# Layer 1 of a four-layer graph network: six of 52 gathered columns come from one-hot products on TensorE

**Profile.** One profiled execution on the slowest core, in us unless ns is written; L12 is line 12 of the kernel. 1 busy time (PEld: TensorE's weight loads), 2 busy tenths in 40 slices (PEclk: granted clock), 3 DMA queues, 4 the chain that ended last, 5 costly groups with the idle time before them and its releaser, 6 DMA issues. The chain is left out here.

```text
span 9885.6 us, 48675 instructions
## 1 busy us (share of the span) xinstructions
PE 2007.4 (20%) x8728; PEld 878.9 (9%) x8728; DVE 5146.5 (52%) x8673; ACT 1243.5 (13%) x2838; POOL 7280.7 (74%) x7519
## 2 busy tenths in 40 slices
PE   3300000000000000002000000000004888888882
PEld 2200000000000000002000000000003322222220
DVE  9805211112111111112366666666993999999994
ACT  0000000000000000000000000000362434444431
POOL 6777777776777777777777777777485777777775
PEclk9999999999999999998555555555555555555555
DMA  1351111111211222112133333333351122212121
GB/s 33 14 17 48 34 29 29 29 29 36 55 46 54 55 55 55 48 52 61 53 109 109 94 103 109 103 94 102 120 208 38 32 43 43 43 39 43 39 43 27
DMA packets 402956, 586.85 MB, mean 59 GB/s; under 512 B 225158, under 2 KB 336961, under 8 KB 382166
## 3 DMA queue, kind: packets, MB, share of 16 engines
q0 software_dynamic: 232160, 148.47, 10.7%
q1 hardware_dynamic: 110918, 354.04, 10.5%
q10 hardware_dynamic: 59824, 83.85, 3.4%
HBM read 348.70 MB, written 237.17 MB: 59 GB/s over the span
## 5 line engine op out<-in xcount | busy, mean ns | idle before, releaser
L576 POOL DMA_INDIRECT arena<-tab,arena x4992 | 4739.8, 949 | 1507.9 <-issue 1507.7
L576 POOL DMA_INDIRECT arena<-tab_src,arena x1664 | 1618.5, 973 | 502.3 <-issue 502.3
L1024 PE MATMUL psum<-w_mlp,arena 64*128 64x256 f32 x3328 | 1019.3, 711 | 0.0
L1315 DVE TENSOR_TENSOR arena<-arena,psum 128x1664 f32<-128x1664 f32 x32 | 60.4, 1887 | 1774.3 <-DMA arena<-tab,arena 1774.3
L1343 DVE TENSOR_TENSOR_SCAN arena<-psum,arena 128x52 f32<-128x52 f32 x2048 | 482.5, 307 | 383.0 <-DMA arena<-fill 371.6
L948 PE MATMUL psum<-arena,from_left 128*128 128x32 f32 x6 | 1.9, 411 | 2684.9 <-DVE arena L1075 2232.1
L775 ACT ACTIVATE psum<-cont 128x52 f32 (+1 forms) x64 | 13.9, 218 | 4105.0 <-DMA arena<-in_edge_attr 2148.1
L1246 DVE TENSOR_TENSOR arena<-arena 128x52 f32 x32 | 8.0, 251 | 997.2 <-DMA arena<-tab,arena 994.5
L1556 DVE TENSOR_TENSOR arena<-psum,arena 128x384 f32<-128x384 f32 (+1 forms) x864 | 501.9, 635 | 0.0
L1563 DVE TENSOR_REDUCE arena<-arena 128x192 f32<-128x1536 f32 (+1 forms) x288 | 484.4, 1682 | 0.0
L576 POOL DMA_INDIRECT fetched<-sums,node_idx_sb x392 | 378.4, 965 | 123.9 <-issue 118.2
(11 more groups left out here) (247 smaller groups left out, 4755.1 us busy)
## 6 DMA issues: line engine op xcount, KB each, us to landing
arena<-tab,arena POOLq DMA_INDIRECT x4992, 2.4
sums<-arena SPq DMA_DIRECT2D x96, 832.0 KB, 3.7
fill<-arena ACTq DMA_DIRECT2D x32, 1664.0 KB, 6.6
arena<-in_edge_attr SPq DMA_DIRECT2D x32, 1664.0 KB, 6.8
arena<-fill SPq DMA_DIRECT2D x32, 1664.0 KB, 7.9
message_logits<-arena SPq DMA_DIRECT2D x32, 1664.0 KB, 11.7
arena<-message_logits SPq DMA_DIRECT2D x32, 1664.0 KB, 7.6
sums<-arena ACTq DMA_DIRECT2D x32, 884.0 KB, 3.6
```

The lines of the kernel that those rows point to most:

```text
L576: pool.indirect_dma_start(out=to, out_offset=None, in_=table, in_offset=bass.IndirectOffsetOnAxis(ap=idx, axis=0)).then_inc(done, 16)
L1024: last = pe.matmul(to(half), l3_h[q][on, t * P:(t + 1) * P], w_mlp2[on, :], start=False, stop=True)
```

**Old kernel.**

- median of 3 runs: 9886.38 us
- profiled execution, its own time: 9887.44 us
- its span: 9885.6 us
- PE busy: 2007.4 us (20%)
- DVE busy: 5146.5 us (52%)
- ACT busy: 1243.5 us (13%)
- POOL busy: 7280.7 us (74%)

**Reference program.**

```python
edge_index = jnp.stack([src, dst])
h = jnp.maximum(_layernorm(x, axis=-1), 0.0)
x = x + _L1_gnn_ref(h, edge_index, edge_weight)

def _L1_gnn_ref(x, a, e):
    src = a[0]
    tgt = a[1]
    msgs = x[src] * e[:, None]
    out = jax.ops.segment_sum(msgs, tgt, num_segments=x.shape[0])
    return out
```

**Modification.** GpSimd gathers only the first 46 columns of a layer-1 block. For the other six, one block ahead: VectorE splits each source index into its group of 14 nodes (pick_block = index // 14, of which a partition holds 7) and the place in the group (pick_rest); ScalarE spreads pick_block over 128 columns; TensorE turns it with the identity, so that every partition has the block numbers of all 128 edges; VectorE compares them with the partition's own seven block numbers (one-hots, two columns of edges in an operation); TensorE multiplies, for each column, seven one-hots of 128 x 128 with seven pieces of h_sb of 128 x 448 and sums them in PSUM, all fp32; VectorE multiplies the 14 candidates of each edge with a mask of pick_rest and sums over the 14 into the row buffer. The load of a block's indices now waits for rows_free and not for gathered. Some semaphores of other layers are merged into two that count on.

```diff
+PICKS = 6
+DIRECT = T - PICKS
+HG = 14
+NHG = J // HG
+RING_P = 4
...
-                free = (L["rows_free"], b + 1) if L is L3 else (L["gathered"][s], turn * (16 * T))
+                free = (L["rows_free"], b + 1) if L is L3 or L is L1 else (L["gathered"][s], turn * (16 * T))
...
-                for t in range(T):
+                for t in range(DIRECT if n == 1 else T):
                     gather(rows[s][:, t, :], tab[n], idx[s][:, t:t + 1], done[t] if done else L["gathered"][s])
...
+            def spread_picks(b):
+
+                act.wait_ge(PICK["split_ready"], b + 1)
+                act.activation(pick_spread, bc(pick_block, [P, PICKS, P], 2), ACT.Copy).then_inc(PICK["spread"], 1)
...
+            def pick_broadcast(b):
+
+                pe.wait_ge(PICK["spread"], b + 1)
+                for x in range(PICKS):
+                    last = pe.matmul(pick_rows[:, x, :], pick_spread[:, x, :], ident[:, :], start=True, stop=True)
+                last.then_inc(PICK["rows_ready"], 1)
+
+            def pick_find(b, s, xs):
+
+                for x in xs:
+                    to = pick_found[(s * PICKS + x) % RING_P]
+                    pe.wait_ge(PICK["onehot_ready"], b * (PICKS // 2) + x // 2 + 1)
+                    pe.wait_ge(PICK["found_free"], b * PICKS + x + 1)
+                    for g in range(NHG):
+                        last = pe.matmul(to, pick_onehot[s][:, x, g, :], flat(h_sb[:, g * HG:(g + 1) * HG, :]),
+                                         start=g == 0, stop=g == NHG - 1)
+                    last.then_inc(PICK["found"], 1)
+
+            pe.wait_ge(S["x_ready"], NORMS[1] + LSTEPS)
+            pick_broadcast(0)
+            with pe.Fori(0, NPAIR - 1) as i:
+                for s in range(2):
+                    pick_find(2 * i + s, s, range(RING_P))
+                    pick_broadcast(2 * i + s + 1)
+                    pick_find(2 * i + s, s, range(RING_P, PICKS))
...
+            def split_picks(b, i, s):
+
+                v.wait_ge(L1["idx_loaded"][s], i * 16 + 16)
+                run(v.tensor_copy(pick_src, l1_idx[s][:, DIRECT:T]))
+                run(v.tensor_scalar(pick_block, pick_src, 1.0 / HG, 0.5 / HG - 0.5, ALU.mult, ALU.add))
+                run(v.tensor_scalar(pick_block, pick_block, float(3 << 22), None, ALU.add))
+                v.tensor_scalar(pick_block, pick_block, float(3 << 22), None, ALU.subtract).then_inc(PICK["split_ready"], 1)
+                v.wait_ge(PICK["split_ready"], b + 1)
+                run(v.scalar_tensor_tensor(pick_rest, pick_block, -float(HG), pick_src, ALU.mult, ALU.add))
+                run(v.tensor_tensor(pick_rest_is[s], bc(pick_rest, [P, PICKS, HG], 2), bc(iota_f[:, 0:HG], [P, PICKS, HG], 1),
+                                    ALU.is_equal))
+
+            def make_onehots(b, s):
+
+                v.wait_ge(PICK["rows_ready"], b + 1)
+                for x in range(0, PICKS, 2):
+                    v.tensor_tensor(pick_onehot[s][:, x:x + 2], bc(pick_rows[:, x:x + 2, :], [P, 2, NHG, P], 2),
+                                    pick_ids.unsqueeze(1).unsqueeze(3).to_broadcast([P, 2, NHG, P]), ALU.is_equal)\
+                     .then_inc(PICK["onehot_ready"], 1)
+
+            def take_found(b, s, xs):
+
+                for x in xs:
+                    found = pick_found[(s * PICKS + x) % RING_P].rearrange("p (h f) -> p h f", f=F)
+                    v.wait_ge(PICK["found"], b * PICKS + x + 1)
+                    v.tensor_tensor(pick_chosen[x % 2], found, bc(pick_rest_is[s][:, x, :], [P, HG, F], 2), ALU.mult)\
+                     .then_inc(PICK["found_free"], 1)
+                    v.wait_ge(PICK["found_free"], RING_P + b * PICKS + x + 1)
+                    ins = v.tensor_reduce(l1_rows[s][:, DIRECT + x, :], pick_chosen[x % 2].rearrange("p h f -> p f h"), AX.X, ALU.add)
+                if xs.stop == PICKS:
+                    run(ins)
+
+            def picks_ahead(b, i, s, more=True):
+
+                take_found(b, s, range(RING_P))
+                if more:
+                    split_picks(b + 1, i + s, 1 - s)
+                take_found(b, s, range(RING_P, PICKS - 1))
+                if more:
+                    make_onehots(b + 1, 1 - s)
+                take_found(b, s, range(PICKS - 1, PICKS))
+
+            def l1_block(i, s):
...
+                v.wait_ge(L1["gathered"][s], i * (16 * DIRECT) + 16 * DIRECT)
...
+            with dve.loop(NPAIR - 1, 2 * (bursts(F) + 6)) as i:
+                l1_block(i, 0)
+                picks_ahead(2 * i + 1, i, 1)
+                l1_block(i, 1)
+                picks_ahead(2 * i + 2, i + 1, 0)
```

More of the change, by code:

```diff
@@ L51 @@
 SF = 6
+PICKS = 6
[3 more added lines that the diff above has]
+RING_P = 4
+AT_R = 4
 PER_TURN = 2 * NG
@@ L63 @@
 assert EP >= N_EDGES + P and C % T == 0 and NB % RING == 0 and C % (2 * KB) == 0 and J % (2 * LT) == 0 and CUTS[-1] == T
+assert J % HG == 0 and HG * F <= 512 and PICKS % 2 == 0 and PICKS * P <= 1024
 assert all(len(cols) % 2 == 0 for cols in GROUPS) and NG == NPART * PG
@@ L229, in build @@
         l1_carry = take(F)
+        pick_src = take(PICKS)
+        pick_block = take(PICKS)
+        pick_rest = take(PICKS)
+        pick_spread = take(PICKS * P, PICKS, P)
+        pick_rest_is = [take(PICKS * HG, PICKS, HG) for _ in range(2)]
+        pick_onehot = [take(PICKS * NHG * P, PICKS, NHG, P) for _ in range(2)]
+        pick_chosen = [take(HG * F, HG, F) for _ in range(2)]
+        pick_ids = take(NHG)
+        pick_base = take(1)
         l1_zero = take(ZCH)
@@ L303, in build @@
         iota_near = bank[3][:, 0, 0:P]
+        pick_rows = flat(psum)[:, 4 * 512:4 * 512 + PICKS * P].rearrange("p (x e) -> p x e", e=P)
+        pick_found = [psum[:, n, 0:HG * F] for n in (1, 3, 6, 7)]
         def layer_sems(n, single, double=""):
@@ L314, in build @@
         order_known table_stored carry_done fix_fetched fix_ready fix_scattered nodes_fetched0 nodes_fetched1""".split()}
+        PICK = {n: sem("pick_" + n) for n in "split_ready spread rows_ready onehot_ready found found_free".split()}
         SORT = {n: sem("sort_" + n) for n in """targets_ready row_ready cursor_fetched place_ready placed order_loaded
         column_ready moved0 moved1 moved2 ef_turned ef_ready stored dve_step tick""".split()}
-        L0 = layer_sems(0, "target_scattered target_loaded first_fetched last_ready max_rows_ready diff_ready exp_done "
-                           "scale_ready")
+        L0 = layer_sems(0, "target_scattered target_loaded first_fetched diff_ready exp_done scale_ready")
         L1 = layer_sems(1, "target_zeroed", "edge_loaded near_ready")
-        L2 = layer_sems(2, "target_scattered row_fetched target_loaded target_used logits_ready dst_loaded diags_ready "
-                           "rows_ready diff_ready exp_ready ends_ready others_ready alpha_ready inputs_ready ones_ready "
+        L2 = layer_sems(2, "target_scattered row_fetched target_loaded target_used logits_ready dst_loaded "
+                           "diff_ready exp_ready alpha_ready inputs_ready ones_ready "
                            "msg_free scaled exp_done normed z_used goes_on_ready attn_near", "edge_loaded logits_stored near_ready")
@@ L782, in _ @@
                 act.dma_start(fill2_rows[:, s * ZCH:(s + 1) * ZCH], l1_zero).then_inc(L1["target_zeroed"], 16)
+                spread_picks(s)
             with act.Fori(1, NPAIR) as i:
@@ L786, in _ @@
                     act.dma_start(fill2_rows[:, bass.ds((2 * i + s) * ZCH, ZCH)], l1_zero).then_inc(L1["target_zeroed"], 16)
+                    spread_picks(2 * i + s)
             def normed(i):
@@ L817, in _ @@
             act.wait_ge(L2["msg_free"], 2)
-            act.wait_ge(L2["others_ready"], 1)
+            act.wait_ge(S["rows_ready"], 10)
             act.activation(l2_goes_on, bc(l2_cont[:, 0:T], [P, F, T], 1), ACT.Copy).then_inc(L2["goes_on_ready"], 1)
@@ L933, in _ @@
             last.then_inc(S["rows_ready"], 1)
[L935 to L939, removed]
+            pe.wait_ge(S["diag_ready"], 4)
+            pe.matmul(bank[1][:, 0, 0:P], ones[:, :], diag[:, 0, :], start=True, stop=True).then_inc(S["rows_ready"], 1)
+            pe.wait_ge(S["diag_ready"], 5)
+            pe.matmul(bank[2][:, 0, 0:P], ones[:, :], diag[:, 1, :], start=True, stop=True).then_inc(S["rows_ready"], 1)
+            pe.wait_ge(S["diag_ready"], 6)
             pe.matmul(bank[3][:, 0, 0:F + 1], diag[:, 3, :], l0_last[:, 0:F + 1], start=True, stop=True)\
@@ L966, in linear_pe @@
                         last.then_inc(LIN["done"][s], 1)
+            def pick_broadcast(b):
[19 more added lines that the diff above has]
+                    pick_find(2 * i + s, s, range(RING_P, PICKS))
+            for s in range(2):
+                pick_find(NB - 2 + s, s, range(RING_P))
+                if s == 0:
+                    pick_broadcast(NB - 1)
+                pick_find(NB - 2 + s, s, range(RING_P, PICKS))
             carry(L1["rows_free"], NB + 2, l1_carry)
```

(44 more changed lines are left out.)

**Estimate beforehand.** The prediction took GpSimd's gathers to bound layer 1 before and after: six fewer save 7.47 us a block, 239 us over 32 blocks, less some microseconds lost at the layer's start and to busier memory, giving 9651 us, range 9636 to 9690.

**Effect.** Faster: a run takes 2.4% less time than it did.

The changed kernel takes 9643.99 us (median of 4 runs, 9642.07 to 9648.04); the kernel before, measured beside it, took 9885.07 us. The ratio is 0.9757, with a 95% interval from 0.974 to 0.9774: 241 us or 2.4% faster.

A forecast was written before the change was run, and what follows sets the result against it.

The forecast's parts named there:

- GpSimd as the limit: Layer 1: gathers run back to back at 1.245 us; removing 6 of 52 saves 7.47 us a block, 239 us over 32.
- VectorE at about 25 us a block: Layer 1: one-hots about 6 us, products with sums about 7, index arithmetic about 2, plus today's 9.7; fits beside the gathers.
- TensorE at 37 us a block at 2.4 GHz: Layer 1: 42 fp32 products, broadcasts and a pause take 37 us, against 68 to 70 at 1.2 GHz; mostly 2.4 expected.
- The reason for the high clock: Layer 1's new products use all rows and columns, dense for 20 us and more, so mostly 2.4 GHz was expected.
- The other side: Layer 1: clock stays at 1.2 GHz, TensorE limits at about 70 us a block, kernel near 10045 us; slower given 0.11.
- Some microseconds lost at the layer's start and to busier memory: Layer 1: some microseconds lost at its start and to busier memory, taken off the 239 us gain.
- The allowance: The some microseconds expected lost at layer 1's start and to busier memory, included in the forecast of 9651 us.

**Why the prediction was right.**

The main cause: GpSimd issues the gathers of layer 1 one after another at 1.245 us each, and nothing else in that layer sets the time, before the change or after it. With all 52 gathers put back beside the one-hot products the kernel took 9885.55 us, the time of before (ratio 0.9998, interval 0.9988 to 1.0007); with 46 gathers and no products at all it took 9647.36 us, the time of the changed kernel (9643.99 us). The gain is the six gathers, all of it, and the work that replaced them is free. The prediction was 9651 us with a range of 9636 to 9690, and the time is 7 us below the point.

Step by step:

- **GpSimd as the limit: six gathers fewer are worth 7.47 us a block, 239 us in all.** Right. The gathers kept their pace to three digits (574.1 us for 461, against 638.9 us for 513 before), the block went from 64.95 to 57.47 us, and the last block of layer 1 starts 239.4 us earlier.
- **VectorE at about 25 us a block.** Right: in a stretch of 1000 us of layer 1 it was busy 443.7 us, which is 25.5 us a block. Of its parts the one-hots were 5.9 us, as forecast, the index arithmetic 1.1 us where 2 were forecast, and the six products with their sums 9.2 us where 7 were forecast. The sum over 14 candidates takes 911 ns, while the product on as many elements takes 618 ns and a sum of as many elements over features that lie side by side 611 ns. The candidates are read with a stride; that this is the reason was not tried. It did not matter: VectorE still waited 22 us a block.
- **TensorE at 37 us a block at 2.4 GHz, 68 to 70 us at 1.2 GHz, and mostly 2.4 GHz.** The sizes were right. The products of one block took 32.4 us and the broadcasts 2.7 us; with the 3.3 us of pause that stay when every product is done twice, that is 38.4 us. The clock is granted at 0.50 when a burst begins and at 1.00 for nearly the whole of it. The weight loads of the products, 0.75 us apart in a window at 0.50 and 0.375 us at 1.00, show both levels at work: 1.5 and 0.75 us for a product of 448 columns. The Trainium skill, "TensorE: Matmul & The Clock Gate", section "What's actually happening", says that the array's default is the throttled clock and that activity releases it; this trace agrees in layer 1, with 0.50 in the pause from 3240 to 3254 us and 1.00 in the burst from 3203 to 3233 us. It does not in layer 3 of the kernel before, where TensorE was busy for 10.00 of 10 us (7680 to 7690 us) at 0.50; there the measurement decides. "FP8 and Floating Point Precision", section "TensorE Precision Notes", also of the Trainium skill, gives true fp32 four passes through the array; by an estimate from that, 4 x 448 columns at 2.4 GHz are 747 ns, and the trace agrees with 0.75 us.
- **The reason for the high clock: all 128 rows in use.** Not shown, and the choice of the level came out right without it. The prediction leaned on a window of the kernel before with a mean clock of 0.67, called dense transposes over all 128 rows. The timeline of that window tells otherwise: the 14 records of transposes at 7550.82 us took 3.17 us, as long as at 0.50 (3.16 us at 7568.84 us), and it was the 28 records of products behind them, which use 33 rows, that ran at the high level (3.31 us, against 6.18 us for the same products at 7571.93 us). Which of the two raised the clock, the window does not show. That the new products would get the high level was thus a guess that came true.
- **The other side: the clock stays at 1.2 GHz, TensorE becomes the limit at about 70 us a block, and the kernel takes 10045 us.** It did not happen, but its price was about right. With every product done twice, which at 2.4 GHz takes TensorE as long as single products at 1.2 GHz, the kernel took 10018.97 us and a block 68.9 us, with VectorE waiting for products (611.6 us of 1000) and no longer for gathers. That is 130 us slower than the kernel before. So the clock would have decided: by an estimate from this run, at 1.2 GHz, the level of layer 3, the change would have lost about 130 us and not gained 241. No run held the clock down; this one reproduces only the time that TensorE would then have taken.
- **Some microseconds lost at the layer's start and to busier memory.** Wrong, by about 4 us. The first block's one-hot products (they start at 2438 us and end before its gathers have landed at 2490) fit within its 46 gathers, the first block is itself 7.6 us earlier, and the gathers are not slowed at all. The allowance is what stands between 9886.38 - 239 = 9647 and the forecast of 9651; the rest of the distance to 9644 us is within what runs of one kernel differ by (9642.07 to 9648.04 us).

What stays open: why the same engine is granted 1.00 here and 0.50 through almost all of layer 3, where it is busy too. The prediction took the number of rows in use as the reason (128 here, 32 or 64 there); no run varied the rows alone. Open too is what a gather's 1.245 us are made of. The runs changed how many gathers there are and what runs beside them; none changed what a gather moves, so they do not tell GpSimd's own work from a wait for the queue that carries its transfers out.

**What to carry to other kernels.**

Where one engine's issue is the limit and the others wait, work moved off it is worth its pace times its count, no more and no less, and the work that replaces it is free up to the idle time that the others can fill. That is less than the idle time on the page: of TensorE's 22 us a block about 19 could be filled, since 3.3 us stayed even with every product done twice. With eight columns moved and not six the kernel took 9566.24 us, 78 us less for 80 by the pace, and TensorE's pause had gone from 22 to 9 us. Before moving work to TensorE in fp32, price it at both levels of the clock: here a block took 35 us of TensorE's time at the high level, and would take about 69 us at the low one (an estimate, from 1.5 us a product and a run with every product done twice), on either side of the 57.5 us that had to be kept.

**What the runs showed of the hardware that was not expected.**

- The indirect DMAs on GpSimd kept their pace whatever ran beside them: 944 ns and a gap of 300 ns each, with VectorE busy at 15% or at 44%, TensorE idle or at 60%.
- The clock can hold over a pause. With the products done twice, TensorE's pauses of 3.2 to 3.5 us left it up in 17 of 31 blocks (broadcasts of 1.60 us) and brought it down in 14 (2.93 us; mean granted clock 0.98 from 3000 to 4000 us), while after the pauses of 21 to 23 us of the changed kernel the broadcasts always took 2.93 us (mean clock 0.79 in the same stretch). One pause of 3.22 us of the changed kernel, before 2466 us, brought it down too.
- A granted clock of 1.00 in a profile need not be a level that was at work. At the start of the first burst of layer 1 it reads 1.00 while the weight loads are 0.75 us apart, as at 0.50; and in the kernel before, 14 records of transposes took 3.17 us at 4558 us with 1.00, and 3.16 us at 7569 us with 0.50.
- The fp32 weight loads of 128 columns cost nothing here: each takes 0.34 us at the low level and 0.19 us at the high one, beside products of 448 columns that keep TensorE busy throughout (2.00 of 2 us from 3258 us on at 0.50, 13.00 of 13 us from 3220 us on at 1.00).
